# Self-attention stage: scale and bias of the exponentials out of pointers, and semaphores that count up over the stage in place of drains

### What is the reference?

```python
q, k, v = (split_heads(h @ w) for w in (w_q, w_k, w_v))      # h = layernorm(x)
attn = softmax(einsum('bnqd,bnkd->bnqk', q, k) * HEAD_DIM ** -0.5)
o = einsum('bnqk,bnkd->bnqd', attn, v)                       # heads side by side: 512 x 1024
y = o @ w_proj + b_proj + h
x = x + layernorm(y) * ln_gamma + ln_beta
```

### Which lines change?

The tiles `probs_up` and, for the exponentials, `s_scale` are no longer operands: ACT loads the scale into a register once, behind a new semaphore `s_scaled` that a new drain of DVE raises in the prologue, and the bias is a number in the instruction. Semaphores raised in a fixed order (`lows_made`, `turned_out`, `projected`, `row_taken`, `powers_made`, `av_taken`, `xn_rows`) now count up over the whole stage and are waited for at a value that is worked out beforehand (`count_jobs`), so that several engines can wait on one; they are set back at the end. With that the drains that carried a second increment go, and the waits on these semaphores have no decrement. Tokens with one consumer (`st_full`, `job_act`, `job_hi`, `row_full`, `p_made`, `d_ready` and others) stay. SP's loop over batches is written out.

```diff
 # counts: the how-manieth increment a job gives, and the one that freed its bank
+        freed_by = {"rows": lows_made, "qk": lows_made, "v": lows_made, "turn": turned_out, "proj": projected}
+        def job(kind, b, at, bank):
+            done = freed_by[kind]
+            total[done] += 1
+            made[kind, b, at] = total[done]
+            freed[kind, b, at] = last_in.get(bank)
+            last_in[bank] = (done, total[done])
...
 # SP
-                with sp.Fori(0, B):
-                    for c in range(HC):
-                        copy_chunk(c)
+                for g in range(B * HC):
+                    copy_chunk(g)
...
 # PE
-                def take(bank):
-                    pe.wait_ge(job_free[bank], 1)
-                    pe.sem_inc(job_free[bank], -1)
+                def take(key):
+                    if freed[key] is not None:
+                        pe.wait_ge(*freed[key])
...
-                    pe.wait_ge(row_taken, 1)
-                    pe.sem_inc(row_taken, -1)
+                    if no:
+                        pe.wait_ge(row_taken, no)
...
-                    pe.wait_ge(st_taken, st_free.get(n, 1))
-                    pe.sem_inc(st_taken, -1)
+                    if st_bank(n) in in_bank:
+                        pe.wait_ge(powers_made, in_bank[st_bank(n)])
+                    in_bank[st_bank(n)] = tile_no(b, h, k) + 1
...
 # ACT
-                    nc.scalar.activation(oT[:, c, :], ps[:, JOB + bank, :], ACT.Copy).then_inc(job_free[bank], 1)
-                    act.drain().then_inc(oT_made, 1)
+                    nc.scalar.activation(oT[:, c, :], ps[:, JOB + bank, :], ACT.Copy).then_inc(turned_out, 1)
...
-                    nc.scalar.activation(p_hi[:, h % 2, k, :], scores, ACT.Exp, bias=probs_up[:], scale=s_scale[:])
-                    nc.scalar.activation(probs[:, h % 2, k, :], scores, ACT.Exp, bias=probs_up[:],
-                                         scale=s_scale[:]).then_inc(st_taken, 1)
-                    if k % 2:
-                        act.drain().then_inc((probs_ready, probs_ready_pool)[k // 2], 1)
+                    nc.scalar.activation(p_hi[:, h % 2, k, :], scores, ACT.Exp, bias=PROBS_UP, scale=score_scale)
+                    nc.scalar.activation(probs[:, h % 2, k, :], scores, ACT.Exp, bias=PROBS_UP,
+                                         scale=score_scale).then_inc(powers_made, 1)
...
+                act.wait_ge(s_scaled, 1)
+                act.sem_inc(s_scaled, -1)
+                act.reg_load(score_scale, s_scale[0:1, 0:1].bitcast(I32))
...
 # DVE
                                                    in1=qk[:, c % 2, (Q_HI, K_HI)[q_or_k], :], op0=ALU.mult,
-                                                   op1=ALU.subtract).then_inc(job_free[bank], 1)
-                    dve.drain().then_inc((q_made, chunk_made)[q_or_k], 1)
+                                                   op1=ALU.subtract).then_inc(lows_made, 1)
...
                                             ALU.max).then_inc(row_taken, 1)
-                    if pair % 2:
-                        dve.drain().then_inc(top_ready, 1)
...
-                def rest(h):
-
-                    dve.wait_ge(probs_ready, 1)
-                    dve.sem_inc(probs_ready, -1)
+                def rest(b, h):
+
+                    dve.wait_ge(powers_made, tile_no(b, h, 1) + 1)
...
                                             inv[:, h % 2].unsqueeze(2).broadcast_to([P, TT, HD]), ALU.mult).then_inc(av_taken, 1)
-                    if h % 2:
-                        dve.drain().then_inc(o_made, 1)
...
                 nc.vector.scalar_tensor_tensor(out=s_scale[:], in0=w_down[:, 0:1], scalar=HD ** -0.5, in1=w_down[:, 1:2],
                                                op0=ALU.mult, op1=ALU.mult)
+                dve.drain().then_inc(s_scaled, 1)
...
 # POOL
-                    pool.wait_ge(top_ready, 1)
-                    pool.sem_inc(top_ready, -1)
+                    pool.wait_ge(row_taken, no)
...
-                    pool.wait_ge(probs_ready_pool, 1)
-                    pool.sem_inc(probs_ready_pool, -1)
+                    pool.wait_ge(powers_made, tile_no(b, h, KT - 1) + 1)
```

More of the change, by code:

```diff
@@ L370, in turn_rows, with product @@
                     last.then_inc(job_act, 1)
-                def product(q_or_k, c, bank):
-                    take(bank)
+                def product(key, q_or_k, c, bank):
+                    take(key)
                     w = (wq, wk)[q_or_k]
@@ L380, in product, with product_v @@
                     last.then_inc(job_act, 1)
-                def product_v(half, t, bank):
-                    take(bank)
+                def product_v(key, half, t, bank):
+                    take(key)
                     for n, (i, j) in enumerate(PARTS):
@@ L409, in project, with rows @@
                     last.then_inc(proj_full, 1)
-                def rows(c, pair):
+                def rows(c, pair, no):
                     s = c % 2
@@ L460, in values, with batch @@
                         last.then_inc(av_full, 1)
-                def batch(finish, more):
+                def batch(b, finish, more):
                     for h in range(H):
@@ L499, in _ @@
[L499 to L503, removed]
+                            product_v(("v", b, h), *VALUES[h], bank_of["v", VALUES[h]])
                 pe.wait_ge(xn_rows, 1)
-                pe.sem_inc(xn_rows, -1)
                 for d in range(DC):
-                    turn_rows(d, d)
+                    turn_rows(-1, d, d)
                 over.turn(pe, peak[:])
@@ L520, in _ @@
                 for pair, (half, t) in enumerate(FIRST_V):
[L521 to L531, removed]
-                for h, t in PROJ_B.items():
[L533 to L538, removed]
-                pe.sem_inc(st_taken, -3)
-                pe.wait_ge(av_taken, 1)
-                pe.sem_inc(av_taken, -1)
+                    rows(0, pair, pair)
+                    product_v(("v", -1, t), half, t, t % 2)
+                for b in range(B):
+                    batch(b, finish=b > 0, more=b < B - 1)
+                values(B - 1, H - 1, range(TT))
+                project(B, 0, 0, PROJ_A[0], bank_of["proj", 0])
+                turn_heads(B, 1, HC - 1, bank_of["turn", 1])
+                for h, t in PROJ_B.items():
+                    project(B, h, 1, t, (h // 2) % 2)
+                for done, n in ((lows_made, total[lows_made]), (turned_out, total[turned_out]), (projected, total[projected]),
+                                (row_taken, PAIRS), (powers_made, B * H * KT), (av_taken, B * H), (xn_rows, B), (ops_used, B * HC)):
+                    pe.wait_ge(done, n)
+                    pe.sem_inc(done, -n)
             @block.scalar
@@ L718, in add_projection @@
                     nc.vector.tensor_tensor(y[:, t, :], ps[:, JOB + bank, 0:D], (y_base, y)[half][:, t, :],
-                                            ALU.add).then_inc(job_free[bank], 1)
-                    if half == 0 and t == TT - 1:
-                        dve.drain().then_inc(y_base_used, 1)
+                                            ALU.add).then_inc(projected, 1)
                 def centre(t):
```

195 lines of the change are left out of this document (104 added, 91 removed).

### What did one profiled run look like?

How to read it: one execution, slowest core, us unless ns; L and a number is a source line. 1 busy time by engine, 2 the same in 40 slices (tenths; PEclk the granted TensorE clock), 3 DMA queues, 4 the chain that set the end, 5 groups by cost and what they waited for, 6 DMA issues and landing times. The chain is left out here.

```text
span 2118.8 us, 42990 instructions
## 1 busy us (share of the span) xinstructions
PE 1660.3 (78%) x13396; PEld 1067.0 (50%) x13396; DVE 1503.3 (71%) x3083; ACT 1446.1 (68%) x2330; POOL 781.7 (37%) x863
## 2 busy tenths in 40 slices
PE   3789999999999989999758988514365588987677
PEld 1456555555556555556537766413143256665333
DVE  6877777787777777777561666767684477776765
ACT  2888988889898888989704577546487344444745
POOL 0434555545455554545500000007452456563000
PEclk9999999999999999999976988755677789998799
DMA  6222323222232222232131222036111411231002
GB/s 201 54 54 55 69 56 69 56 58 65 56 69 56 58 64 56 55 68 56 34 113 41 80 80 71 31 110 224 65 36 35 129 41 30 29 40 20 1 11 70
DMA packets 171134, 135.81 MB, mean 64 GB/s; under 512 B 82259, under 2 KB 153782, under 8 KB 170678
## 3 DMA queue, kind: packets, MB, share of 16 engines
q1 hardware_dynamic: 165558, 118.59, 21.1%
q0 software_dynamic: 5376, 14.69, 3.5%
HBM read 61.92 MB, written 12.58 MB: 35 GB/s over the span
## 5 line engine op out<-in xcount | busy, mean ns | idle before, releaser
L573 ACT ACTIVATE a_p_hi<-ps,a_probs_up,a_s_scale 128x512 f16<-128x512 f32 x512 | 397.8, 777 | 70.7 <-ACTq L571 70.0
L574 ACT ACTIVATE a_probs<-ps,a_probs_up,a_s_scale 128x512 f32<-128x512 f32 x512 | 397.7, 777 | 0.0
L688 DVE TENSOR_REDUCE a_top<-ps 128x2 f32<-128x1024 f32 x256 | 313.2, 1224 | 118.6 <-DVEq L687 118.5
L920 POOL TENSOR_TENSOR a_p_lo<-a_probs,a_p_hi 128x1024 f16<-128x1024 f32 x128 | 276.9, 2163 | 245.2 <-POOLq L919 202.7
L908 POOL TENSOR_TENSOR a_ops<-a_ident_down,a_top 64x256 f16<-64x256 f32 x256 | 159.8, 624 | 288.0 <-POOLq L903 279.5
L697 DVE TENSOR_TENSOR a_p_lo<-a_probs,a_p_hi 128x1024 f16<-128x1024 f32 x128 | 183.8, 1436 | 39.2 <-DVEq L696 39.2
L434 PE MATMUL ps<-a_ops 128*128 128x512 f16 x512 | 195.2, 381 | 14.8 <-PEq L432 14.5
L453 PE MATMUL ps<-a_v_hi,a_p_hi 128*128 128x65 f16 x2048 | 201.8, 195 | 4.4 <-PEq L448 4.2
L456 PE MATMUL ps<-a_v_lo,a_p_hi 128*128 128x64 f16 x2048 | 201.9, 194 | 0.0
L457 PE MATMUL ps<-a_v_hi,a_p_lo 128*128 128x65 f16 x2048 | 201.8, 195 | 0.0
L453 PEld LDWEIGHTS ps<-a_v_hi,a_p_hi 128*128 128x128 f16 x2048 | 189.1, 98 | 24.8 <-issue 13.7
(11 more groups left out here) (516 smaller groups left out, 3675.1 us busy)
## 6 DMA issues: line engine op xcount, KB each, us to landing
a_ops<-a_qk SPq DMA_DIRECT2D x384, 128.0 KB
f_w<-in_L_ffn_W_dram SPq DMA_DIRECT2D x16, 1024.0 KB, 7.5
a_qd<-a_qk SPq DMA_DIRECT2D x128, 64.0 KB
g_stage<-in_L_attn_gp_w_dram SPq DMA_DIRECT2D x8, 1024.0 KB
X<-in_x_dram SPq DMA_DIRECT2D x8, 512.0 KB, 9.7
expert_rows<-gate_u SPq DMA_DIRECT2D x8, 512.0 KB, 2.9
g_stage<-in_L_attn_dp_w_dram SPq DMA_DIRECT2D x8, 512.0 KB
expert_out<-e_c_out SPq DMA_DIRECT2D x8, 512.0 KB, 2.9
```

The costliest lines, as they stand in the source:

```text
L573: nc.scalar.activation(p_hi[:, h % 2, k, :], scores, ACT.Exp, bias=probs_up[:], scale=s_scale[:])
L574: nc.scalar.activation(probs[:, h % 2, k, :], scores, ACT.Exp, bias=probs_up[:], scale=s_scale[:]).then_inc(st_taken, 1)
L688: nc.vector.tensor_reduce(top[:, c % 2, 2 * pair:2 * pair + 2], ps[:, ROW:ROW + 2, :], AX.X, ALU.max).then_inc(row_taken, 1)
L920: nc.gpsimd.tensor_tensor(p_lo[:, h % 2, 2:KT, :], probs[:, h % 2, 2:KT, :], p_hi[:, h % 2, 2:KT, :], ALU.subtract).then_inc(p_made_pool, 1)
```

### How long did it take before?

| | us |
|---|---|
| median of 3 runs (2114.32 to 2120.63) | 2115.4 |
| span of the profiled execution (the page has no other time for it) | 2118.8 |
| of it: prologue, up to the first exponential | 52.9 |
| of it: from the first to the last exponential's start, 8 batches | 996.1 |
| PE, DVE, ACT, POOL busy over the span | 1660.3, 1503.3, 1446.1, 781.7 |

### Did it help?

The kernel now needs 2.7% less time.

| | before | after |
|---|---|---|
| median | 2117.8 us (4 runs, 2114.3 to 2120.6) | 2061.1 us (4 runs, 2060.6 to 2061.7) |
| ratio to before | | 0.973, 95% interval 0.9708 to 0.9753 |
| profiled span | 2118.8 | 2059.0 |

The prediction was 2063, range 2040 to 2094. The time is inside it, but the sum behind it came out for partly wrong reasons: two terms were too large and one that was put at nothing was large.

What follows compares the result with a forecast made beforehand. PE was taken as the bound, with short waits mainly on DVE's row maximum and ACT's exponentials. Terms 41 + 13 + 2.3 + 0.4 + 1 - 0.5 - 5 = 52 us off 2115.4 gave 2063, range 2040 to 2094.

Steps and rivals of the forecast that it cites:

- the transpose bank: PE's 7 waits at line 363, behind a drained row maximum on DVE, would shrink: 2.3 of 8.1 us.
- waits without a decrement: Each saves a small instruction, hidden by queued work where the engine is not waiting: 0, bounds 0 and 3 us.
- DVE's term: Removed drains shorten DVE's chain to the row maximum by some 0.75 us a head, cutting PE's 46 waits: 41 us.
- the end, the clock, the cost: Shorter final wait for POOL 0.4, fewer slow-clock stretches 1, register load, drain and semaphore in the prologue -0.5 us.
- what is late next: DVE's extra work, sums into the rows and last statistics, no longer fits every head: -5 us, bounds 0 and -20.
- The doubling in the first batch: DVE falls behind over two heads at a time there, so PE's waits shrink twice: 6 us added.
- ACT's term: Exponentials at 597 ns in place of 777 and fewer drains remove most PE waits at key tiles: 13 us.
- rivals 2 (687): One pointer's price stays on ACT's exponentials, 687 ns, losing 4 of the 13: 2067 us, chance 0.10.
- 3 (no queueing): A register operand stops ACT queueing exponentials, 0.80 us from start to start: 48 slower, 2163 us, chance 0.08.
- Marks: Signs: under 30 PE waits at the row maximum, some 20 us; middle batch 118 us; ACT below 92.
- Rival 4: All of PE's waits at lines 418, 432 and 363 go: 91 us gained, 2024 us, chance 0.05.
- rival 5: No gain: pauses come back elsewhere, above all at POOL; within 6 of 2115 us, chance 0.06.

Runs made afterwards that it cites:

- the run with only the counts: Changed kernel with both pointers and bare DVE and ACT drains back; counting semaphores, waits without decrement, SP's loop kept, rarer drains out: 2100.4 us, ratio 0.9925.
- the last version: Changed kernel with row sums one at a time in heads 12, 14 and the next batch's 2, 4, second transpose behind the values: 2042.8 us, ratio 0.9636.

### Why the prediction came out, by its steps

| step | predicted | measured |
|---|---|---|
| DVE's drains and the transpose bank | 41 + 2.3 | 22.4 with ACT's part still in (976.8 to 954.4), 31.6 without it |
| ACT's exponentials and drains | 13 | 2.4 with DVE's drains still in (976.8 to 974.4), 11.6 without them |
| the two together | 56.3 | 34.0 |
| waits without a decrement (with bare drains, rarer drains out, SP's loop written out) | 0, at most 3 | 19.3, some 15 without before's sixth batch |
| all of the stage | 52 | 53.3 |

- **The step that failed** is "waits without a decrement ... I take 0, bounds 0 and 3". The argument was that the small instruction is hidden by queued work where the engine does not wait. That is so, but PE's loss is made just where it waits, and there the instruction stands between the release and the matmul: 0.09 us each; the 0.14 of the earlier trace rows was there to be read. Of the 19.3 this is shown for 5.3 on PE and 9.3 with DVE and POOL; the cause of the other 10 stays open. Nearly the same mistake sits in **DVE's term**: the whole 0.33 behind a drained instruction was charged to the drain, while the run with only the counts shows that 0.04 and 0.16 of the two pauses go with the increment and the decrement. Of 0.66 a head some 0.46 was the drains'; 41 x 0.46 / 0.66 = 29, between the 22.4 and 31.6 measured. The total held because what was charged to the wrong part was removed by the same change, and by luck: against 56.3, 0 and -4.1 (the end, the clock, the cost and what is late next) the runs have 34.0 and 19.3, which make up the 53.3 and leave nothing for the rest. The errors of -22.3, +19.3 and +4.1 cancel to 1.1. The prediction also read the chain of the earlier trace rows as without other pauses; the 0.23 ahead of the row maximum stands there, and it is still there after the change.
- The doubling in the first batch, put at 6, is there: it loses 10.3 when the drains come back, a middle batch some 3.
- **ACT's term**: 597 ns, as taken; rivals 2 (687) and 3 (no queueing) are both excluded by the rows. The size 13 is right as the last step (11.6) and wrong as a first one (2.4), since the waits only move: between the run with only the counts and the one with DVE's drains back, those at the key tile fall from 7.9 to 1.4 us and those at the row maximum rise from 47.9 to 54.1.
- **What is late next**, put at -5: head 14 of the fourth batch, behind two sums, takes 9.73 us from exponentials to exponentials where it took 7.71, and 8.44 in the last version with its single sums. In the fourth batch a sum takes 1417 ns in place of 870. The kind was right; its size was not measured by itself: all that the last version takes away is worth 16.2, but part of that was there before the change.
- **Marks**: fewer than 30 places at the row maximum (27) and ACT below 92 (86.6) came; "some 20 us" of waits was 33.2, and a middle batch is 119.3, not 118.
- The transpose bank still stops PE 7 times, 5.1 us in place of 8.1: 3.0 for the 2.3 put down.
- Rival 4 (all waits go) and rival 5 (POOL) did not come; POOL's busy 76.9 of 119.3 stops nothing at PE.

### What carries over to other kernels?

Where an engine's loss is made of short pauses, count every instruction between the release and the restart, the semaphore's own too: a wait without a decrement, on a count that only rises, started the next matmul 0.09 us sooner in each place where PE waited. Price the parts of a change both from the kernel before and from the kernel after, since two parts that feed the same wait are worth less alone (2.1 and 0.2) than together (11.6). When the small pauses are gone, long pieces of work off the bound become the limit: splitting two pairs of sums over four heads gave more than moving them (16.2 against 5.8, both with the transpose moved).

### What did the runs show besides?

Where POOL's and DVE's instructions with two inputs in SBUF (the on-chip memory) overlap, one of them takes longer, and DVE's timing decides which. POOL by line over the stage, in the changed kernel:

```profile
L927 POOL TENSOR_TENSOR a_p_lo<-a_probs,a_p_hi 128x1024 f16<-128x1024 f32 x128 | 276.0, 2157 | 29.2 <-ACT a_probs L599 11.0 <-issue 9.4
L916 POOL TENSOR_TENSOR a_ops<-a_ident_down,a_top 64x256 f16<-64x256 f32 x252 | 262.4, 1041 | 296.5 <-DVE a_top L708 285.9 <-issue 2.2
```

and with DVE's drains back:

```profile
L932 POOL TENSOR_TENSOR a_p_lo<-a_probs,a_p_hi 128x1024 f16<-128x1024 f32 x128 | 343.8, 2686 | 55.6 <-ACT a_probs L599 46.2 <-issue 0.8
L921 POOL TENSOR_TENSOR a_ops<-a_ident_down,a_top 64x256 f16<-64x256 f32 x252 | 157.9, 627 | 339.4 <-DVE a_top L709 328.8 <-issue 2.2
```

The multiplication by the diagonals takes 1041 in the one and 627 in the other, the low part 2157 and 2686: the first is what POOL's 105 us of busy time more are. Two places in the fourth batch of the changed kernel, DVE's side:

```profile
443.11 1.35 DVE L714 TENSOR_TENSOR a_p_lo<-a_probs,a_p_hi 128x1024 f16<-128x1024 f32 x1
...
510.74 2.76 DVE L748 SCALAR_TENSOR_TENSOR X<-a_z,a_lny_rstd,X 128x256 f32<-128x256 f32 x2
```

and POOL's:

```profile
442.76 2.16 POOL L916 TENSOR_TENSOR a_ops<-a_ident_down,a_top 64x256 f16<-64x256 f32 x2 [2.62 <-DVE a_top L708]
...
510.81 2.40 POOL L927 TENSOR_TENSOR a_p_lo<-a_probs,a_p_hi 128x1024 f16<-128x1024 f32 x1 [0.16 <-issue]
```

In the first, POOL's pair takes 2.16 in place of about 1.25 (2 x 0.627) and ends 0.46 behind DVE's subtraction (444.92 against 444.46). In the second, POOL's 2.40 begins inside the first sum, and the second sum ends 0.29 behind it (513.50 against 513.21). The single sums of the last version, 0.48 each against the 2.35 of the second sum here, show what the overlap cost DVE. The Trainium skill, "SBUF — State Buffer", section "SBUF: two separate sides", says that a GpSimd instruction and a VectorE instruction with two SBUF inputs take a shared pair of ports in turn, the first one for its whole length. The trace agrees in that the later one ends only behind the earlier one; but it ends 0.46 and 0.29 behind it, less than the 0.63 and 0.48 that it takes alone, so these rows do not show that nothing of it ran before.
